# One chain of small GpSimd operations for two layer-norm scales, and tile statistics taken half a step later

**Trace summary.** One profiled execution on the slowest core, in us unless ns is written; L12 is line 12 of the kernel. 1 busy time (PEld: TensorE's weight loads), 2 busy tenths in 40 slices (PEclk: granted clock), 3 DMA queues, 4 the chain that ended last, 5 costly groups with the idle time before them and its releaser, 6 DMA issues.

```text
span 668.3 us, 13606 instructions
## 1 busy us (share of the span) xinstructions
PE 625.9 (94%) x3968; PEld 499.2 (75%) x3968; DVE 551.2 (82%) x949; ACT 386.0 (58%) x580; POOL 290.8 (44%) x394
## 2 busy tenths in 40 slices
PE   3699988888998999999999999999999999999997
PEld 2455445544544537998899999999999989999996
DVE  6367889898888874876898998998999899895897
ACT  4667878777777753315456556556655645654220
POOL 5568777777777721004143244344335334212000
PEclk9799999999999998999999999999999999999999
DMA  3546576344444320035799999999999999962992
GB/s 111 173 137 179 169 209 192 113 128 131 126 134 141 88 72 32 1 131 191 217 276 325 281 286 305 284 297 287 301 286 292 301 283 280 309 213 93 325 350 96
DMA packets 88066, 136.06 MB, mean 204 GB/s; under 512 B 10872, under 2 KB 48248, under 8 KB 88032
## 3 DMA queue, kind: packets, MB, share of 16 engines
q1 hardware_dynamic: 80672, 111.53, 54.8%
q0 software_dynamic: 7360, 24.12, 10.7%
HBM read 99.70 MB, written 20.97 MB: 181 GB/s over the span
## 4 chain that ended last, share of the span: by engine, by line
PE 56%; DVE 5%; issue 2%; DMA 1%; ACT 1%; POOL 1%; POOLq 0%; ACTq 0%; DVEq 0%
PE ps_h L1645 11%; PE ps_h L1646 11%; PE ps_h L1647 11%; PE ps_y L1665 6%; PE ps_y L1666 6%; PE ps_y L1667 6%; DVE x L1509 1%; PE ps_o L756 1%; DVE g_f L1323 1%; DMA xt<-ys 1%; PE ps_d L775 1%; DVE x L1354 1%; PE ps_r L1723 1%; PE ps_r L1690 1%; DVE g_lo L1332 0%
## 5 line engine op out<-in xcount | busy, mean ns | idle before, releaser
L1645 PE MATMUL ps_h<-x_hi,w_hi 128*128 128x256 f32 x744 | 210.4, 283 | 0.5 <-DVE g_f L1323 0.4
L1646 PE MATMUL ps_h<-x_lo,w_hi 128*128 128x256 f32 x744 | 209.7, 282 | 0.0
L1647 PE MATMUL ps_h<-x_hi,w_lo 128*128 128x256 f32 x744 | 208.9, 281 | 0.0
L1645 PEld LDWEIGHTS ps_h<-x_hi,w_hi 128*128 128x128 f32 x744 | 133.9, 180 | 4.8 <-issue 3.0
L1646 PEld LDWEIGHTS ps_h<-x_lo,w_hi 128*128 128x128 f32 x744 | 133.7, 180 | 1.3
L1647 PEld LDWEIGHTS ps_h<-x_hi,w_lo 128*128 128x128 f32 x744 | 134.5, 181 | 0.0
L586 DVE TENSOR_REDUCE qmax<-ps_max 128x1 fp32r<-128x512 f32 x128 | 84.4, 681 | 31.9 <-PE ps_max L715 30.4
L1121 POOL DMA_INDIRECT ys<-y_sb,slots_out x46 | 53.7, 1167 | 105.9 <-ACT y_sb L1232 93.1
L715 PE MATMUL ps_max<-k_hl,q_hi 128*128 128x512 f32 x128 | 54.2, 454 | 31.3 <-POOL k_hl L363 27.1
L86 DVE TENSOR_TENSOR w_lo<-w_f,w_hi 128x1408 fp32r<-128x1408 f32 x48 | 75.7, 1617 | 2.1 <-ACT w_hi L75 1.3
L1665 PE MATMUL ps_y<-w_hi,g_hi 128*128 128x512 f32 x186 | 74.8, 402 | 1.0 <-DVE g_lo L1332 0.8
(11 more groups left out here) (181 smaller groups left out, 1222.1 us busy)
## 6 DMA issues: line engine op xcount, KB each, us to landing
w_f<-in_L_ffn_w_dram SPq DMA_DIRECT2D x46, 704.0 KB, 4.5
w_f<-in_L_ffn_w_dram SPq DMA_DIRECT2D x23, 512.0 KB
xt<-x_rows SPq DMA_DIRECT2D x176, 64.0 KB, 5.7
xd<-in_x_dram SPq DMA_DIRECT2D x64, 128.0 KB, 2.7
kd<-in_ctx_dram SPq DMA_DIRECT2D x64, 128.0 KB, 2.7
w_f<-in_L_ffn_w_dram SPq DMA_DIRECT2D x23, 192.0 KB
k_rows<-in_ctx_dram SPq DMA_DIRECT2D x64, 64.0 KB, 2.0
x<-in_x_dram SPq DMA_DIRECT2D x8, 512.0 KB, 4.1
```

The source lines that it names most:

```text
L1645: nc.tensor.matmul(acc, hi[:, c, cols], x_hi[b][:, c, :], start=c == 0, stop=False)
L1646: nc.tensor.matmul(acc, hi[:, c, cols], x_lo[b][:, c, :], start=False, stop=False)
L1647: last = nc.tensor.matmul(acc, lo[:, c, cols], x_hi[b][:, c, :], start=False, stop=c == KC - 1)
```

**Starting point.**

| | before |
|---|---|
| time, median of 3 runs | 670.26 us |
| the profiled execution: time / span | 670.1 us / 668.3 us |
| busy, whole span: PE / DVE / ACT / POOL | 94% / 82% / 58% / 44% |
| window 60 to 255 us: `ps_max` matmuls (L715) waited for GpSimd's `k_hl` (L363) | 15.4 us in 14 waits |
| window 60 to 255 us: ScalarE's `k_hl` (L436) waited for the `ps_s` matmuls (L742) | 29.4 us in 21 waits |
| window 60 to 255 us: `tile_sigma`'s three operations (L327, L329, L332), mean | 246, 594, 261 ns |

**Task.**

```python
def _layernorm(x, axis=-1, eps=1e-05):
    m = jnp.mean(x, axis=axis, keepdims=True)
    v = jnp.var(x, axis=axis, keepdims=True)
    return (x - m) / jnp.sqrt(v + eps)

# attention, per head: q = layernorm(x), k = v = ctx
s = SCALE * jnp.log(k_length.astype(jnp.float32))[:, None, None, None]
attn = jax.nn.softmax(s * jnp.einsum('bhdq,bhdk->bhqk', qh, kh), axis=-1)
out = jnp.einsum('bhqk,bhdk->bhdq', attn, vh)

x = x + attention(_layernorm(x), ctx, ctx, lengths)
x = x + experts(_layernorm(x))        # 8 experts, top 2, and a shared one
```

**Change tried.**

`pair_sigma` makes, from pair 3 on, the scale of a finished tile together with that of the pair ahead: the additions and the powers of both are one instruction each, on two and four columns, and one more instruction makes the tile's shift. `tile_sigma` is no longer called in each pair, only for the last tiles. In pair i the tile whose scale is made is i - 3. VectorE takes the statistics of tile i - 2 at the end of its half-step (i, 1), no longer in (i, 0), but for the last two pairs. ScalarE's and TensorE's programs are unchanged.

```diff
--- before.py
+++ after.py
@@ -141,13 +141,16 @@
     neg_ident = sb("neg_ident", [P, P], F32R)
     zeros_f = sb("zeros_f", [P, L])
     stats = [sb(f"stats{p}", [P, 6]) for p in range(2)]
-    mv = [sb(f"mv{p}", [P, 2]) for p in range(2)]
-    rstd = sb("rstd", [P, 4])
-    var_e = sb("var_e", [P, 1])
+    mv_both = sb("mv_both", [P, 2, 2])
+    mv = [mv_both[:, 0, :], sb("mv1", [P, 2])[:, :]]
+    rstd_all = sb("rstd_all", [P, 2, 2, 2])
+    rstd = rstd_all[:, 0, :, :].rearrange("p h s -> p (h s)")
+    var_both = sb("var_both", [P, 2])
+    var_e = var_both[:, 0:1]
     minus_half = sb("minus_half", [P, 1])
     stats2 = sb("stats2", [P, 6])
-    mv2 = sb("mv2", [P, 2])
-    rstd2 = sb("rstd2", [P, 2])
+    mv2 = mv_both[:, 1, :]
+    rstd2 = rstd_all[:, 1, 0, :]
     qmax = [sb(f"qmax{p}", [P, KC], F32R) for p in range(2)]
     len_i = sb("len_i", [P, B], I32)
     len_f = sb("len_f", [P, B])
@@ -324,28 +327,38 @@
         def inverse_sigma(made, count, mean_var, out):
 
 
-            nc.gpsimd.tensor_scalar(var_e[:, :], mean_var[:, 1:2], EPS, None, ALU.add).then_inc(rstd_step, 1)
+            nc.gpsimd.tensor_scalar(var_e, mean_var[:, 1:2], EPS, None, ALU.add).then_inc(rstd_step, 1)
             pool.wait_ge(rstd_step, count * 2 + 1)
-            nc.gpsimd.tensor_tensor(out[:, 0:1], var_e[:, :], minus_half[:, :], ALU.pow).then_inc(rstd_step, 1)
+            nc.gpsimd.tensor_tensor(out[:, 0:1], var_e, minus_half[:, :], ALU.pow).then_inc(rstd_step, 1)
             pool.wait_ge(rstd_step, count * 2 + 2)
             pool.sem_inc(pool_passed, 1)
             nc.gpsimd.tensor_scalar(out[:, 1:2], mean_var[:, 0:1], out[:, 0:1], -1.0, ALU.mult,
                                     ALU.mult).then_inc(made, 1)
 
-        def pair_sigma(i, calls):
+        def pair_sigma(i, calls, tile):
 
             pool.wait_ge(stats_made, i + 3)
+            if tile:
+                if not isinstance(i, int) or i >= 6:
+                    pool.wait_ge(xhat_made, i - 5)
+                pool.wait_ge(stats2_made, i - 4)
             pool.sem_inc(pool_passed, 1)
-            nc.gpsimd.tensor_scalar(var_e[:, :], mv[0][:, 1:2], EPS, None, ALU.add).then_inc(rstd_step, 1)
+            n = 2 if tile else 1
+            nc.gpsimd.tensor_scalar(var_both[:, 0:n], mv_both[:, 0:n, 1], EPS, None, ALU.add).then_inc(rstd_step, 1)
             pool.wait_ge(rstd_step, calls * 2 + 1)
             pool.sem_inc(pool_passed, 1)
-            nc.gpsimd.tensor_tensor(rstd[:, 0:4:2], var_e[:, :].to_broadcast([P, 2]),
-                                    minus_half[:, :].to_broadcast([P, 2]), ALU.pow).then_inc(rstd_step, 1)
+            nc.gpsimd.tensor_tensor(rstd_all[:, 0:n, :, 0], var_both[:, 0:n].unsqueeze(2).to_broadcast([P, n, 2]),
+                                    minus_half[:, :].unsqueeze(2).to_broadcast([P, n, 2]), ALU.pow).then_inc(rstd_step, 1)
             pool.wait_ge(rstd_step, calls * 2 + 2)
             pool.sem_inc(pool_passed, 1)
             nc.gpsimd.tensor_scalar(rstd[:, 1:4:2], mv[0][:, 0:1].to_broadcast([P, 2]), rstd[:, 0:1], -1.0, ALU.mult,
                                     ALU.mult).then_inc(rstd_both, 1)
+            if tile:
+                nc.gpsimd.tensor_scalar(rstd2[:, 1:2], mv2[:, 0:1], rstd2[:, 0:1], -1.0, ALU.mult,
+                                        ALU.mult).then_inc(rstd2_made, 1)
             pool.wait_ge(rstd_both, i - 1)
+            if tile:
+                pool.wait_ge(rstd2_made, i - 4)
             pool.sem_inc(pool_passed, 1)
             nc.gpsimd.tensor_copy(rstd[DH:P, 0:2], rstd[0:DH, 0:2]).then_inc(rstd_made, 1)
             nc.gpsimd.tensor_copy(rstd[0:DH, 2:4], rstd[DH:P, 2:4]).then_inc(rstd_made, 1)
@@ -387,6 +400,8 @@
             pool.wait_ge(stats2_made, t + 1)
             pool.sem_inc(pool_passed, 1)
             inverse_sigma(rstd2_made, calls, mv2, rstd2)
+            pool.wait_ge(rstd2_made, t + 1)
+            pool.sem_inc(pool_passed, 1)
 
 
         for n in range(3):
@@ -399,27 +414,28 @@
                 if isinstance(i, int) and i == 0:
                     calls += 1
             if within(i, 0, 4):
-                pair_sigma(i + 2, calls)
+                pair_sigma(i + 2, calls, not isinstance(i, int) or i >= 3)
                 calls += 1
                 queries(i + 2, 0, calls)
             if isinstance(i, int) and i == 1:
                 pool.wait_ge(x1_landed[0], 16)
+            if isinstance(i, int) and i == NT - 2:
+                tile_sigma(i - 3, calls)
             if not isinstance(i, int) or 1 <= i < NT - 1:
                 add_attention(i - 1)
-            if not isinstance(i, int) or i >= 2:
-                tile_sigma(i - 2, calls)
-                pool.wait_ge(rstd2_made, i - 1)
-                pool.sem_inc(pool_passed, 1)
 
         pair(0, 3)
         pair(1, 5)
-        with pool.Fori(2, NT - 2) as i:
-            pair(i, i * 2 + 2)
-        calls = (NT - 2) * 2 + 2
+        pair(2, 6)
+        pair(3, 7)
+        with pool.Fori(4, NT - 2) as i:
+            pair(i, i + 4)
+        calls = NT + 2
         pair(NT - 2, calls)
-        pair(NT - 1, calls + 1)
-        for t in range(2):
-            tile_sigma(NT - 2 + t, calls + 2 + t)
+        tile_sigma(NT - 4, calls + 1)
+        pair(NT - 1, calls + 2)
+        for t in range(NT - 3, NT):
+            tile_sigma(t, calls + 5 + t - NT)
 
     @block.scalar
     def _(act):
@@ -672,7 +688,10 @@
                 normalize(i - 1)
             if p == 0 and within(i, p, -2):
                 values(i, b, turns)
-            if p == 0 and within(i, p, -4):
+            if isinstance(i, int) and i >= NT - 2:
+                if p == 0:
+                    tile_stats(i - 2)
+            elif p and within(i, p, -4):
                 tile_stats(i - 2)
             if p == 0 and within(i, p, -8):
                 tile_turn(i - 4, b)
```

**Outcome.** Run time went up by 4.1%.

The changed kernel takes 696.9 us (median of 4 runs, 695.93 to 697.67) where the kernel before takes 669.75 us on the same chip: a ratio of 1.0406, with a 95% interval of 1.0385 to 1.0427. It is 27 us slower. The span of the profiled execution is 695.4 us.

What follows compares the result with a forecast made beforehand. The prediction took the attention stage's ring of engines handing work around as the bound: 1.24 us won and 1.7 to 2.4 us lost per pair, over eleven pairs about 9 us more, giving 679 us, range 669 to 687.

Steps and rivals of the forecast that it cites:

- The direction: Whole kernel: slower by over 0.3% at chance 0.79, within 0.3% at 0.07, faster by over 0.3% at 0.14.
- GpSimd's scale ahead of the low keys: GpSimd, one half-step per pair: removing three operations starts low keys up to about 2 us earlier, ending TensorE's 1.24 us wait.
- The scale, made behind q_lo in the middle of GpSimd's pair: GpSimd's pair i: scale of tile i-3 ready at about 176.0 or 176.8 us, while x_hat stood at 173.32 on ScalarE.
- The wait loses 1.7 to 2.4 us a pair: TensorE's weighted values: numerators end at 177.5 to 178.3 us, weighted values began at 177.07; pair 0.5 to 1.2 us longer.
- the 9 us of the prediction: Attention loop, pairs 3 to 13: eleven longer pairs add 6 to 13 us, say 9.
- That sum: Each attention pair: 1.24 us won at low keys, 1.7 to 2.4 us lost behind, so 0.5 to 1.2 us longer.
- The moved statistics fall into free time: VectorE: the statistics, moved within the pair, fall into time that is then free; no cost was given.
- The strongest way to the other side: ScalarE: slack absorbs the delay, 1.24 us of eleven pairs (14 us) is kept, 657 us; faster by over 0.3% chance 0.14.

**Why the prediction was wrong.**

The prediction was 679 us with a range of 669 to 687; 696.9 us was measured. The direction was right, and so was the main cause: the kernel is slower because the tile's scale now comes about 3 us after ScalarE wants it for x_hat (the normalized tile), and ScalarE, whose program keeps its order, holds the numerators (its copy of the weighted values out of PSUM) and with them TensorE behind it. With a constant in place of that scale in the first eleven tiles, and every other part of the change kept, the kernel took 666.0 us, 30.9 us less than the changed kernel and less than the kernel before. Of the 27 us about 9 are what the stalls leave net, as forecast; the prediction put nothing for the two other parts, 11.7 us of low clock behind the stalls and about 5 us in the last pairs. A pair is one turn of the attention loop, for two heads.

- *GpSimd's scale ahead of the low keys (the low parts of the keys) costs TensorE 1.24 us a pair, and this is won.* It held, nearly: with the wait for the scale taken away the mean pair fell from 14.44 us before to 13.45 us, by 0.99 us.
- *The scale, made behind q_lo in the middle of GpSimd's pair, comes 2.7 us or more after x_hat's old place, and ScalarE waits for it.* It held: eleven waits of 2.74 to 3.17 us, 33.0 us together. The power on four columns took 1.03 us where two had taken 0.72, as estimated.
- *The wait loses 1.7 to 2.4 us a pair, so that a pair is 0.5 to 1.2 us longer.* The stall alone did just this: with TensorE kept busy in it by matmuls that nothing reads the pair was 15.24 us, 1.79 us over the pair without a wait (of which some 0.2 us, by an estimate, are the added matmuls' own) and 0.80 us over the pair before. Eleven times 0.8 is the 9 us of the prediction.
- *That sum was taken to be all: here the step failed.* It counted the matmuls behind the stall at the speed they had before. TensorE stood idle 1.7 to 2.3 us in each of eleven stalls, and behind nine of them the granted clock was 0.50 to 0.67 in the next two to five microseconds, so that part of them ran at 1.2 in place of 2.4 GHz; eight matmuls of 1.94 us took up to 3.63 us. With the stall filled by matmuls that nothing reads, the clock stayed at 1.00 and the kernel took 685.2 us: the clock is 11.7 us of the 27, or 1.12 us a pair beside the 0.80 us that the stall leaves net. The Trainium skill, "TensorE: Matmul & The Clock Gate", section "What's actually happening", says that "the default state is throttled, and activity releases the throttle"; the trace agrees (0.65 behind the stall, 1.00 behind the filled one), though behind two of the eleven stalls the clock stayed at 1.00.
- *The change was costed for eleven pairs, and nothing for the end.* After the eleventh x_hat the changed kernel is 5.1 us longer, and with the constant scale still 5.5 us. The timeline of the changed kernel, 246 to 262 us, shows a second wait of the same kind, in the last pair but one:

```profile
252.84 0.26 POOL L335 TENSOR_SCALAR rstd_all<-mv_both,rstd_all 128x1 f32<-128x1 f32 x1 [0.21 <-POOL rstd_all L332]
253.14 0.81 ACT L493 ACTIVATE x_hat<-x,rstd_all 128x512 f32<-128x512 f32 x1 [2.00 <-POOL rstd_all L335]
253.21 0.69 DVE L643 BATCH_NORM_STATS2 stats<-x 128x6 f32<-128x512 f32 x1 [3.94 <-POOL rstd_all L335]
...
255.89 0.49 PE L734 MATMUL ps_max<-k_hl,q_hi 128*128 128x512 f32 x1 [3.19 <-DVE qmax L602]
```

There the statistics stay in the first half-step while the scale that must be made before them (of the tile before) now stands later in GpSimd's program. VectorE waits 3.94 us for it, and TensorE 3.19 us for the maxima behind; after that, from 255.8 to 260.8 us, the granted clock was 0.66. From the eleventh x_hat to the thirteenth, the stretch around this wait, the changed kernel takes 28.50 us where the kernel before takes 24.55, so that 3.95 of the 5.1 us lie there. With the constant scale in the first eleven tiles, which leaves this wait (4.03 us of TensorE), the same stretch takes 28.81 us. That the wait alone makes the stretch longer was not tried, and the last 1.2 us, behind the last x_hat, stay open.
- *The moved statistics fall into free time.* The time is not quite free, but they did no harm to the total: put into the kernel before alone they gave 669.3 us, a ratio of 0.9993 (0.9981 to 1.0004). TensorE then waited 7.5 us in ten waits for VectorE's maxima, and 5.6 us for the low keys in place of 15.4.
- *The strongest way to the other side was that slack on ScalarE absorbs the delay, with 657 us.* There was some slack, but too little: ScalarE's waits for TensorE's low-part scores, 29.4 us in 21 waits before (60 to 255 us), fell to 14.5 us in 13 (60 to 285 us), and of its 33.0 us of waits for the scale 22.5 us still came out as eleven stalls of TensorE. Without the wait the kernel did come out faster, but at 666.0 us, since part of the gain was lost at the end.

That a delay on ScalarE passes to what stands behind it agrees with the Trainium skill, "TensorE: Matmul & The Clock Gate", section "Architectural detail: the array is 16× 32×32, not 1× 128×128", by which ScalarE's and VectorE's queues keep strict order: in the trace the numerators start 0.72 us behind x_hat's start, after the scale has come, though the last matmuls into `ps_o` had ended at 168.1 us, 5.7 us before the numerators began.

Applying the scale half a step later on ScalarE took the wait away and gave 680.7 us only: the store of x_hat then came late in SyncE's program, the loads behind it came late too, and ScalarE waited 23.6 us for keys. So in this kernel x_hat could not be moved alone: its store and the loads behind the store in SyncE's program would have to move with it.

**What to carry to other kernels.**

When a result is made at another place in one engine's program, look up the place of its consumer in the other engine's program, and of what stands behind the consumer there: a shorter chain that delivers later than its reader stands can be a loss, though it saves instructions. A stall of TensorE costs more than its length if the clock falls behind it, so look at the granted clock of the stretch that follows, and cost those matmuls at both levels. The last pairs of a pipelined loop can have an order of their own, as here, and then need a sum of their own.

**What the runs showed of the hardware.**

In the changed kernel the granted clock was low behind nine of eleven stalls of TensorE of 1.7 to 2.3 us, as 0.65 from 174.60 to 179.50 us after 2.15 us of waiting. In the two others it stayed at 1.00, after stalls of 1.74 us and 2.34 us; the length of the stall does not tell them apart, since another of 1.74 us had a low clock behind it. With sixteen small matmuls, 2.0 us together, in each of these stalls the clock stayed at 1.00, and the kernel with 176 more matmuls was 11.7 us faster.
